# Second MLP and adaptive convolution in the order of image pairs 0, 2, 1, 3

### Which function is being tuned?

```python
# end of the second layer
hbr = layer_norm(x.transpose(0, 2, 3, 1), norm2_g, norm2_b)
hbr = jax.nn.gelu(hbr @ fc1_w + fc1_b, approximate=False)
hbr = hbr @ fc2_w + fc2_b
x = x + hbr.transpose(0, 3, 1, 2)
# third layer: every image makes its own 3x3 taps; the mask keeps four of the nine
pooled = x.mean(axis=(2, 3))
t = pooled @ w1.T
t = gamma * (t - running_mean) * jax.lax.rsqrt(running_var + EPS) + beta
t = jax.nn.relu(t)
wt = t @ w2.T + b2
wt = wt.reshape(b * DIM, 1, K, K) * jnp.tile(MASK, (b, 1, 1, 1))
out = conv_general_dilated(x.reshape(1, b * c, h, w), wt, ..., feature_group_count=b * DIM)
out = out + jnp.tile(bias, (b,))[None, :, None, None]
# start of the fourth layer
x = conv1x1(x, W_in)
x = conv_general_dilated(x, W_dw, (1, 1), 'SAME', ..., feature_group_count=Din)
x = x + b_dw[None, :, None, None]
x_proxy = conv1x1(x, W_xd)
```

### What does the change do?

The four pairs go through normalisation, MLP, pooling, tap weights and taps in the order 0, 2, 1, 3. In the MLP, fc1 of the next pair is split in two parts, and its first part is issued ahead of the last fc2 matmul of the pair before. Squeeze, excite, their activation and the bias addition are done for one pair at a time (two columns instead of eight), into the PSUM banks of POOL_BANK. The squeezes of the first two pairs stand in the MLP's instruction stream, one pair behind; their excites too. The squeezes of the last two stand ahead of `conv3(0, 1)`, their excites between `conv3(0, 1)` and `conv3(2)`. On VectorE the taps of the first pair stand ahead of the addition of the third pair, those of the second ahead of the addition of the fourth. On ScalarE the first taps of the first two pairs stand behind the Gelus of the third and of the fourth pair, those of the last two between the bias steps `take_x3(1)` and `take_x3(2)`. The copies: GpSimd now makes both halves of a3 for three pairs, and ScalarE only a3[0] of the second pair. One more table load is asked for ahead of the copies. The amount of arithmetic is the same.

```diff
 
 X3_BANK = (3, 6, 7, 6, 7, 6)
 TAIL_BANK = (6, 0)
+PAIR_ORDER = (0, 2, 1, 3)
+POOL_BANK = (0, 2, 1, 0)
 PX_BANK = (4, 5, 6, 7, 6, 7, 6, 7)
 
...
                 op().then_inc(bn_ready, 1)
             for t in (x2, a2, *a3):
                 pool.memset(t[:], 0.0).then_inc(late_set, 1)
-            for e in range(4):
-                rstd_1(1, e)
+            for k in range(4):
+                pool.wait_ge(var_ready, 4 + k + 1)
+                pool.tensor_tensor(st1[:, PAIR_ORDER[k], 3], st1[:, PAIR_ORDER[k], 2], neg_half8[:, 0:8], ALU.pow).then_inc(rstd_ready, 1)
             pool.wait_ge(late_set, 8)
-            for p, e in enumerate((0, 2, 1, 3)):
-                pool.wait_ge(a_ready, 6 * p + 6)
-                for shift in range(2):
-                    src = a2[64:64 + C, 2 * e:2 * e + 2, shift:PADW, :]
-                    dst = a3[1][64 * shift:64 * shift + C, 2 * e:2 * e + 2, 0:PADW - shift, :]
-                    if p or shift:
-                        pool.wait_ge(maps_copied[1], 2 * p + shift)
-                    pool.tensor_copy(dst, src).then_inc(maps_copied[1], 1)
-            pool.wait_ge(maps_copied[1], 8)
+            for k, e in enumerate(PAIR_ORDER):
+                pool.wait_ge(a_ready, 6 * k + 6)
+                for half in range(2):
+                    if k == 1 and half == 0:
+                        continue
+                    for shift in range(2):
+                        src = a2[64 * half:64 * half + C, 2 * e:2 * e + 2, shift:PADW, :]
+                        dst = a3[half][64 * shift:64 * shift + C, 2 * e:2 * e + 2, 0:PADW - shift, :]
+                        pool.tensor_copy(dst, src).then_inc(maps_copied[half], 1)
+            for half in range(2):
+                pool.wait_ge(maps_copied[half], 8)
             for row in (0, LINE - 2):
                 pool.memset(hst[:, :, :, row:row + 2], 0.0).then_inc(late_set, 1)
 
...
 
             add_projected(0)
             variance_1(0)
-            for e in (1, 2, 3):
+            for e in PAIR_ORDER[1:]:
                 add_projected(e)
             second_normal(0)
-            for e in (1, 2, 3):
-                variance_1(e)
-                if e > 1:
-                    second_normal(e - 1)
+            for k in (1, 2, 3):
+                variance_1(PAIR_ORDER[k])
+                if k > 1:
+                    second_normal(k - 1)
             second_normal(3)
 
-
-            dve.wait_ge(late_set, 5)
-            for e in range(4):
+            def second_maps(k):
+                e = PAIR_ORDER[k]
                 dve.wait_ge(y2_ready, e + 1)
-                dve.wait_ge(fc2_done, e + 1)
+                dve.wait_ge(fc2_done, k + 1)
                 step(dve.tensor_tensor(x2_pair(e), B8[e][0:64 + C, :].rearrange("p (i y x) -> p i y x", i=4, x=4),
                                        y2[0:64 + C, 2 * e:2 * e + 2, :].rearrange("p b (y x i) -> p i (b y) x", x=4, i=4), ALU.add))
                 dve.tensor_reduce(pooled[:, 2 * e:2 * e + 2], x2[:, 2 * e:2 * e + 2, :, 1:1 + IMG], AX.XY, ALU.add).then_inc(pooled_ready, 1)
-            dve.wait_ge(wt_done, 1)
-            dve.tensor_tensor(wt2[:], B8[5][0:112, 0:32].rearrange("p (t b) -> p t b", t=4),
-                              l2w[0:112, U_B2:U_B2 + 4].unsqueeze(2).to_broadcast([112, 4, 8]), ALU.add).then_inc(wt_ready, 1)
-            dve.wait_ge(wt_ready, 1)
-            for p, j0 in enumerate((0, 4, 2, 6)):
+
+            def tap_weights(k):
+                e = PAIR_ORDER[k]
+                dve.wait_ge(wt_done, k + 1)
+                dve.tensor_tensor(wt2[:, :, 2 * e:2 * e + 2], B8[POOL_BANK[k]][0:112, 8:16].rearrange("p (t b) -> p t b", t=4),
+                                  l2w[0:112, U_B2:U_B2 + 4].unsqueeze(2).to_broadcast([112, 4, 2]), ALU.add).then_inc(wt_ready, 1)
+
+            def row_taps(k):
+                j0 = 2 * PAIR_ORDER[k]
+                dve.wait_ge(wt_ready, k + 1)
                 for tap in range(3):
                     for j in (j0, j0 + 1):
                         if tap:
-                            dve.wait_ge(a_ready, 6 * p + 2 * tap - 1 + j - j0)
+                            dve.wait_ge(a_ready, 6 * k + 2 * tap - 1 + j - j0)
                         else:
-                            dve.wait_ge(a_begun, 2 * p + j - j0 + 1)
+                            dve.wait_ge(a_begun, 2 * k + j - j0 + 1)
                         dve.scalar_tensor_tensor(a2[:, j, 2:17, 1:17], x2[:, j, 0:15, tap:tap + 16], wt2[:, tap, j:j + 1],
                                                  a2[:, j, 2:17, 1:17], ALU.mult, ALU.add).then_inc(a_ready, 1)
+
+            dve.wait_ge(late_set, 5)
+            second_maps(0)
+            second_maps(1)
+            tap_weights(0)
+            row_taps(0)
+            second_maps(2)
+            tap_weights(1)
+            row_taps(1)
+            second_maps(3)
+            tap_weights(2)
+            tap_weights(3)
+            row_taps(2)
+            row_taps(3)
             dve.wait_ge(a_ready, 24)
 
 
@@ -1217,25 +1241,50 @@
                     else:
                         rows, dst = slice(64 * part, 64 * part + 64), by_row[0:64, 1, part::2]
                     act.activation(dst, B8[b][rows, :].rearrange("p (m y x) -> p m y x", m=2, x=4), ACT.Gelu).then_inc(h_ready, 1)
-            for e in range(4):
-                act.wait_ge(zT_done, 4 + e + 1)
+            def second_affine(k):
+                e = PAIR_ORDER[k]
+                act.wait_ge(zT_done, 4 + k + 1)
                 act.activation(xs2[0:64 + C, e, :], B8[4][0:64 + C, :], ACT.Identity, scale=l1w[0:64 + C, V_GC:V_GC + 1],
                                bias=l1w[0:64 + C, V_GC + 1:V_GC + 2]).then_inc(xs_ready, 1)
-                if e > 1:
-                    act.wait_ge(fc2_done, e - 1)
-                for u in range(3):
-                    act.wait_ge(fc1_done, 3 * e + u + 1)
-                    act.activation(g1[:, e % 2, u, :], B8[5 + u][:], ACT.Gelu,
+
+            def gelu_late(k, us):
+                if k > 1:
+                    act.wait_ge(fc2_done, k - 1)
+                for u in us:
+                    act.wait_ge(fc1_done, 3 * k + u + 1)
+                    act.activation(g1[:, k % 2, u, :], B8[5 + u][:], ACT.Gelu,
                                    bias=l1w[:, V_FB + u // 2:V_FB + u // 2 + 1]).then_inc(g1_ready, 1)
+
+            def squeeze_act(k):
+                e = PAIR_ORDER[k]
+                act.wait_ge(t_done, k + 1)
+                act.activation(t2[:, 2 * e:2 * e + 2], B8[POOL_BANK[k]][0:64, 0:2], ACT.Relu, scale=l2w[0:64, U_BN:U_BN + 1],
+                               bias=l2w[0:64, U_BN + 1:U_BN + 2]).then_inc(t_ready, 1)
+
+            def first_tap(k):
+                act.wait_ge(wt_ready, k + 1)
+                for j in (2 * PAIR_ORDER[k], 2 * PAIR_ORDER[k] + 1):
+                    act.activation(a2[:, j, 1:17, 1:17], x2[:, j, :, 0:16], ACT.Identity, scale=wt2[:, 3, j:j + 1],
+                                   bias=l2w[0:112, U_BIAS:U_BIAS + 1]).then_inc(a_begun, 1)
+
+            second_affine(0)
+            gelu_late(0, (0, 1))
+            second_affine(1)
+            gelu_late(0, (2,))
             act.wait_ge(bn_ready, 6)
-            act.wait_ge(t_done, 1)
-            act.activation(t2[:], B8[4][0:64, 0:8], ACT.Relu, scale=l2w[0:64, U_BN:U_BN + 1], bias=l2w[0:64, U_BN + 1:U_BN + 2]).then_inc(t_ready, 1)
-            act.wait_ge(late_set, 8)
-            act.wait_ge(wt_ready, 1)
-            for j in (0, 1, 4, 5, 2, 3, 6, 7):
-                act.activation(a2[:, j, 1:17, 1:17], x2[:, j, :, 0:16], ACT.Identity, scale=wt2[:, 3, j:j + 1],
-                               bias=l2w[0:112, U_BIAS:U_BIAS + 1]).then_inc(a_begun, 1)
-
+            for k in range(1, 4):
+                if k > 1:
+                    squeeze_act(k - 2)
+                gelu_late(k, (0, 1))
+                if k < 3:
+                    second_affine(k + 1)
+                gelu_late(k, (2,))
+                if k == 2:
+                    act.wait_ge(late_set, 8)
+                if k > 1:
+                    first_tap(k - 2)
+
+            act.preload_act_table_set("natural_log_exp_and_others")
 
             def take_gates(u, g):
 
@@ -1294,14 +1343,18 @@
                         take(c)
 
             act.preload_act_table_set("natural_log_exp_and_others")
-            for p, e in enumerate((0, 2, 1, 3)):
-                act.wait_ge(a_ready, 6 * p + 6)
-                for shift in range(2):
-                    src = a2[0:C, 2 * e:2 * e + 2, shift:PADW, :]
-                    dst = a3[0][64 * shift:64 * shift + C, 2 * e:2 * e + 2, 0:PADW - shift, :]
-                    act.activation(dst.rearrange("p b y x -> p b (y x)"), src.rearrange("p b y x -> p b (y x)"), ACT.Copy).then_inc(maps_copied[0], 1)
-            for m in range(3):
-                take_x3(m)
+            act.wait_ge(a_ready, 12)
+            for shift in range(2):
```

(102 more changed lines are left out.)

### What does the profiler show before the change?

How to read it: one execution, slowest core, us unless ns; L and a number is a source line. 1 busy time by engine, 2 the same in 40 slices (tenths; PEclk the granted TensorE clock), 3 DMA queues, 4 the chain that set the end, 5 groups by cost and what they waited for, 6 DMA issues and landing times.

```text
span 946.7 us, 20432 instructions
## 1 busy us (share of the span) xinstructions
PE 765.9 (81%) x7926; PEld 507.4 (54%) x7926; DVE 799.2 (84%) x2011; ACT 575.0 (61%) x857; POOL 236.0 (25%) x270
## 2 busy tenths in 40 slices
PE   2699999999999999999999969799578667533346
PEld 1467877787788778877777753384122111100013
DVE  7899999999889999989999944744629999899984
ACT  1387777778778777787767733214456665555133
POOL 6222222222222222222222221572201221212101
PEclk9799999999999999999999978788786655555667
DMA  8200000000000000002000000100003674667501
GB/s 235 67 2 3 2 2 2 2 2 2 2 1 2 2 1 3 1 2 109 1 2 2 2 1 7 45 1 0 1 1 68 122 134 81 131 127 137 104 0 33
DMA packets 11622, 34.13 MB, mean 36 GB/s; under 512 B 1879, under 2 KB 4359, under 8 KB 11271
## 3 DMA queue, kind: packets, MB, share of 16 engines
q0 software_dynamic: 5904, 21.24, 11.7%
q1 hardware_dynamic: 5623, 11.60, 4.0%
HBM read 10.81 MB, written 0.79 MB: 12 GB/s over the span
## 4 chain that ended last, share of the span: by engine, by line
PE 53%; DVE 32%; ACT 6%; issue 5%; POOL 1%; DMA 1%; POOLq 0%; DVEq 0%; ACTq 0%
PE narrow L1470 7%; DVE prod L982 4%; PE wide L1391 4%; PE scores_a L1451 4%; DVE prod L990 3%; PE scores_b L1451 3%; PE last L1549 3%; PE wide L1535 3%; DVE mx L608 3%; PE narrow L1500 2%; PE last L1522 2%; PE narrow L1403 2%; DVE v L602 2%; PE scores_a L1440 2%; DVE hst L994 2%
## 5 line engine op out<-in xcount | busy, mean ns | idle before, releaser
L379 POOL TENSOR_TENSOR stb<-stb,neg_half 128x4 f32<-128x4 f32 x48 | 48.4, 1008 | 329.4 <-DVE stb L673 329.4
L1470 PEld LDWEIGHTS narrow<-v,pt 128*64 128x64 f32 x2304 | 82.2, 142 | 16.5 <-issue 16.5
L1108 ACT ACTIVATE d<-d 128x768 f32<-128x768 f32 x96 | 80.7, 841 | 16.3 <-DVE d L620 15.6
L1470 PE MATMUL narrow<-v,pt 128*64 128x54 f32 x2304 | 88.5, 229 | 0.0
L1714 PE MATMUL scores_b<-xb,gates_w 128*32 128x512 bf16 x192 | 27.1, 581 | 60.3 <-DVE yo L1002 52.5
L1124 ACT ACTIVATE ga<-wide 128x512 f32<-128x512 f32 x48 | 28.7, 598 | 67.4 <-PE wide L1535 67.4
L602 DVE COPY v<-narrow 64x96 f32<-64x96 f32 x192 | 49.0, 255 | 13.5 <-PE narrow L1403 10.8
L1108 ACT ACT_TABLE_LOAD x46 | 59.0, 1283 | 0.8
L1132 ACT ACT_TABLE_LOAD x46 | 59.0, 1283 | 0.8
L1391 PE MATMUL wide<-xa,wts 113*120 113x256 f32 x192 | 55.9, 415 | 0.8 <-ACT xa L1084 0.8
L374 POOL TENSOR_TENSOR sta<-sta,neg_half 128x4 f32<-128x4 f32 x48 | 53.0, 1104 | 12.6 <-DVE sta L561 12.6
(11 more groups left out here) (348 smaller groups left out, 2223.2 us busy)
## 6 DMA issues: line engine op xcount, KB each, us to landing
gsum<-mag POOLq DMA_DIRECT2D x14, 512.0 KB, 4.6
ysum<-yo POOLq DMA_DIRECT2D x7, 768.0 KB, 5.6
ysum<-xd POOLq DMA_DIRECT2D x6, 768.0 KB, 5.8
gsum<-mag POOLq DMA_DIRECT2D x14, 256.0 KB, 4.7
wts<-in_wpack SPq DMA_DIRECT2D x6, 442.0 KB, 6.4
sed_w<-in_sed_in SPq DMA_DIRECT2D x1, 2304.0 KB, 8.0
graw<-in_gates_in SPq DMA_DIRECT2D x1, 1152.0 KB, 4.9
x_all<-in_x_tok SPq DMA_DIRECT2D x8, 96.0 KB, 3.0
```

What stands on the lines that cost most here:

```text
L379: pool.tensor_tensor(st[n % 2].stb[:, 1], st[n % 2].stb[:, 0], neg_half[:, 0:TILES], ALU.pow).then_inc(rstd2, 1)
L1108: act.activation(d, d, ACT.Exp).then_inc(p_ready[u], 1)
L1470: op = pe.matmul(y_ps[64 * b:64 * b + 64, q * VO:(q + 1) * VO], t.pt[:, q, h, 64 * b:64 * b + 64], t.v[:, q, b, h * VO:(h + 1) * VO], star ...
```

### How long did it take before?

| what | us |
|---|---|
| median of 3 executions | 947.7 |
| lowest, highest | 946.01, 948.82 |
| the profiled execution | 948.81 |
| its span in the trace | 946.7 |
| busy: TensorE | 765.9 (81%) |
| busy: VectorE | 799.2 (84%) |
| busy: ScalarE | 575.0 (61%) |
| busy: GpSimd | 236.0 (25%) |
| mean granted TensorE clock, share of full speed | 0.856 |

### What did the forecast say?

It took the work as bound first by TensorE, then by a serial chain. The convolution 3.9 us earlier, less 1.9 us for two excites, left 2.0 us; it predicted 945.4 us from 947.7, range 941.8 to 948.8.

### Did it help?

The edit saved 0.74% of the run time.

The changed kernel took 944.22 us (median of 9; 939.0 to 946.73) beside 949.9 us of the kernel before (median of 9; 946.01 to 952.5). The ratio is 0.9926, 95% interval 0.9906 to 0.9947: 7.0 us less, by the interval 5.0 to 8.9; the two medians lie 5.7 us apart. The profiled execution of the changed kernel took 946.73 us; its span is 944.9 us.

A forecast was written before the change was run, and what follows sets the result against it.

The forecast's parts named there:

- The last fc2 matmul would end 3.3 us later: Second MLP on TensorE: two squeezes, two excites (0.95 us each) and later second fc1 parts delay its end about 3.3 us.
- VectorE then sets the start of the convolution: Behind the MLP: VectorE's adding, pooling, weights and taps end at 672.7 us; the convolution starts near 673.0.
- That start would be 3.9 us earlier: Convolution's first pass: starts near 673.0 us instead of 676.91, with row taps of 3 and 3.1 us for two pairs.
- Two excites between the passes cost 1.9 us: TensorE between the convolution's first two passes and its third: two excites run there, taking 1.9 us.
- The clock probably falls again in the pause; if not, 2 us more: Pause ahead of the convolution: the clock probably falls again; if it stayed up, about 2 us more won.
- The late taps end before VectorE is needed: VectorE, taps moved behind the convolution's start: they end before VectorE is next needed; no size given.
- The strongest way to be slower, waits of TensorE in the MLP: MLP: TensorE waits for ScalarE, the clock halves, the stage outgrows the chain's loss: about 951 us; slower had chance 0.15.

The follow-up runs named there:

- second measurement: The changed kernel, source unchanged, measured once more against the kernel before: 946.21 us against 947.97, ratio 0.9949 (0.9915 to 0.9982).

### Why was the prediction right in direction and too small in size?

Predicted were 945.4 us from 947.7, a gain of 2.3 us; measured were ratios of 0.9926 and 0.9949, 7.0 and 4.8 us. The time fell inside the predicted range (944.22 us in 941.8 to 948.8), the gain was two to three times the forecast one. That the time came within 1.2 us of the forecast is in part luck: the kernel before took 949.9 us in this measurement and not the 947.7 that the forecast started from, and a ratio of 0.9926 on 947.7 us would have been 940.7 us, outside the range. Nor was the direction foretold with confidence: faster by over 0.3% had a chance of 0.42, hardly any difference one of 0.43. The sum of the prediction left 2.0 us; where the other 0.3 us come from it does not say.

**The main cause.** Pooling, tap weights and taps of the two pairs that the fourth layer's convolution reads run under the MLP instead of behind it. From the first fc1 of the second MLP to the scan's first product the kernel before takes 68.0 and 67.9 us in two traces, the changed one 63.9 and 64.0: 4.0 us. With that overlap undone, and pair order, split fc1 and small products by pair kept, the stage takes 68.4 us and the kernel 950.9 us, 0.9994 of the kernel before (0.9978 to 1.0009). Without the overlap, then, nothing of the gain is left. In that kernel the chain behind the MLP is 2.3 us longer than in the kernel before, mostly by eight small products in a row, and the MLP 1.0 us shorter. So, as an estimate from these traces, up to 1 us of the 4.0 could be due to the split and reordered MLP, and 3 us or more to the overlap.

**Point by point:**

- *The last fc2 matmul would end 3.3 us later because squeezes and excites (the two small products that lead to the tap weights) are put between the matmuls of the MLP.* It ended 1.0 us later: 19.4 us after the first fc1 instead of 18.4. This term was the first that was mis-sized. The prediction names 0.95 us for each of the four, which are 3.8 us and not 3.3; an excite took 0.87 us, a squeeze 0.16. Together they cost 2.0 us (17.4 us without them, with the split kept), but issuing part of the next fc1 ahead of the last fc2 matmul gives back 2.0 us (21.4 us with fc1 in one piece). The prediction counted the split as a delay of the first pairs and not as work that fills TensorE's waits for the Gelus.
- *VectorE then sets the start of the convolution.* Right, by a little: TensorE waited 4.35 us for the pooling of pair 3, which ended at 671.76 us, but the last copies that the convolution reads ended only 0.2 us earlier.
- *That start would be 3.9 us earlier.* It was 6.8 us earlier (24.3 instead of 31.05 us after the first fc1; 27.1 were forecast). This is the term on which the forecast failed. Row taps began 1.6 us sooner than forecast (14.5 us against 16.1 after the first fc1), and six row taps took 2.3 us (662.31 to 664.63), then 2.7, where 3.0 and 3.1 were put down. The 0.5 us of a row tap was an average over 24 (11.96 us) of two kinds: in the kernel before 18 last 0.46 to 0.47 us and start 0.38 us apart, and six, those beside copies of GpSimd, last 0.90 to 0.93 us. In the changed kernel only one of the first twelve stands beside a copy.
- *Two excites between the passes cost 1.9 us.* They cost 1.7: moved behind the third pass, they let it start 1.8 us earlier. The kernel with that move reached the gates only 0.7 us earlier, as TensorE then waited for VectorE.
- *The clock probably falls again in the pause; if not, 2 us more.* Right in both halves as far as the first passes go: it fell to 0.50 at about 670 us, with TensorE idle since 667.5, and with the pause filled by five matmuls that nobody reads the third pass started 2.1 us earlier (the gates 3.2 us). The Trainium skill, "TensorE: Matmul & The Clock Gate", section "What's actually happening", has the gate set the clock by recent activity, at two levels; the kernel with the filled pause agrees, with a granted clock of 1.00 from the added matmuls to the end of the third pass.
- *The late taps end before VectorE is needed.* Right: they end at 692.69, and VectorE's casts wait for TensorE until 698.00.
- *Behind the third pass the prediction put down no change.* There was one: over the projection's first 4 us the clock was 0.54 and 0.60 before (695 to 697 and 697 to 699 us) and 0.50 and 0.52 in the changed kernel (692 to 694 and 694 to 697 us), and 1.0 us was given back between its start and the gates. What lowered the clock there was not isolated.
- *The strongest way to be slower, waits of TensorE in the MLP.* It did not come: TensorE was busy 19.13 of 20 us there at a clock of 0.98.

The balance in the traces: -6.8 at the convolution, +1.7 for the excites, -0.15 in the passes, +1.0 in the projection, +0.2 up to the scan, together -4.1 us.

**What stays open.** 4.0 us lie inside the interval of the second measurement (1.7 to 8.1 us less) and outside that of the first (5.0 to 8.9). The stretch just ahead of the MLP takes 15.4 us or 10.6, by whether the granted clock falls there; both forms were seen in the kernel before, and the short one also in the changed kernel with its late excites moved. In the second measurement the changed kernel's times form two groups, four at 938.99 to 939.56 us and six at 945.36 to 947.35. What separates the groups is not shown: no trace of the changed kernel fell into the lower one, and a trace of the kernel before with the short form was only 1.1 us shorter in all. That the part of the first ratio beyond 4.0 us is chance of this kind was argued from eight traces, not shown; a true influence of the change ahead of the stage was seen in none of them. What the pair order and the move of the copies to GpSimd are worth by themselves was not run.

### What carries over to other kernels?

When a stage ends in a serial chain (reduce, small products, elementwise, copy) and the next stage needs only part of its results, order the pairs by who is needed first and run their chain under the matmuls of the others; count the gain at the wait that ends last. A small product costs an in-order TensorE its full time (0.87 us for an excite, with eight weight loads; 0.16 for a squeeze, with two): put it where TensorE waits anyway, but look at what the engines behind them must then do next. A mean over like instructions can hide two kinds, and the part that is moved may be all of one kind. A gain of a few us under a spread of 7 is read from the stage, from one fixed instruction to another in two traces, and checked by undoing that one part.

### What did the runs show of the hardware that was not expected?

- The row taps of VectorE (112x240, fp32) last about twice as long when a copy of GpSimd (48 partitions, fp32) runs beside most of them. In the kernel before the first seven, and then the three at the first pair of copies:

```profile
L911 DVE SCALAR_TENSOR_TENSOR a<-x,wt,a x7: 464/465/471, 669.0 to 671.3; 112x240 f32<-112x240 f32 x7
...
L911 DVE SCALAR_TENSOR_TENSOR a<-x,wt,a x3: 464/896/930, 671.3 to 672.6; 112x240 f32<-112x240 f32 x3
```

  The three figures behind the count are ns: least, median, most. Over the 192 row taps of the eight traces the two kinds do not mix: 145 last 452 to 473 ns, and no copy runs beside any of them for more than 318 ns; 47 last 848 to 932 ns, each with at least 588 ns of a copy beside it. ScalarE was at work beside both kinds. No run took the copies away, so this is read from how they fall together.
- The stretch ahead of the second MLP took 15.4 us in one trace of the kernel before and 10.6 us in another, with mean granted clocks of 0.63 and 1.00 over the last 14 us; over all eight traces, of six kernels, it was 15.4 us six times and 10.6 us twice. Ahead of the fall TensorE had waited 1.3 us for ScalarE and then run small matmuls (96 rows, 96 columns), and it had done just the same in the two traces where the clock stayed up. The Trainium skill, "TensorE: Matmul & The Clock Gate", section "What's actually happening", says that what the gate watches runs on freely and doesn't reset when a kernel starts, so that the point of change varies. In the traces it does vary for one program, here with 4.8 us at one place; that this is the reason no run here shows.
- Five matmuls without any use made the stage shorter: with them in TensorE's pause the gates came 3.2 us earlier after the first fc1 than in the changed kernel (50.93 and 54.08 us). The kernel took 940.98 us, a ratio to the kernel before of 0.9897 (0.9872 to 0.9922), beside 0.9926 (0.9906 to 0.9947) without them; the whole times alone do not part the two.
